# Gating one pair of heads at a time on GpSimd, and a later, piecewise split of the next weights

### What does this kernel compute?

```python
proj = jnp.einsum('bld,pd->blp', hidden_states, W_in)
gate = proj[..., :INTER]                       # INTER = 64 heads x 64
...
hbc = jax.nn.silu(xc + conv_b[None, :, None]).transpose(0, 2, 1)   # xc: causal 4-tap convolution
...
Y_diag = jnp.einsum('bhcls,bcshp->bclhp', scores * Lmat, xdt)
...
g = y * jax.nn.silu(gate)
gg = g.reshape(B, L, G, INTER // G)            # G = 8 groups
var = jnp.mean(gg * gg, axis=-1, keepdims=True)
gg = gg * lax.rsqrt(var + EPS)
out_norm = gg.reshape(B, L, INTER) * norm_weight
return jnp.einsum('bli,di->bld', out_norm, W_out)
```

### What was edited?

GpSimd gates one pair of one sequence (128x256) right after the pair before it, from q = 3 on, instead of one sequence (128x1024) at q = 5, 9, 13 and after the last q. The second half of the split of the next group's weights moves: ScalarE's high part from q = 3 to q = 12, GpSimd's low part from one operation at q = 3 to pieces of 2, 2 and 1 tiles at q = 13, 14 and 15. The raw weights come in two transfers, each with a semaphore of its own, and the second is issued late in the step. The last group's step keeps its gating.

```diff
+LATE_TILES = {13: (5, 7), 14: (7, 9), 15: (9, 10)}
...
-        w_loaded = sem("w_loaded")
+        w_loaded = [sem(f"w_loaded{k}") for k in range(2)]
...
-            sp.wait_ge(w_lo_done, 2)
-            sp.dma_start(w_raw[:, 0:NT * KT * P], w_in[1]).then_inc(w_loaded, 16)
+            def load_weights(n, part):
+                cols = slice(0, SPLIT_T * KT * P) if part == 0 else slice(SPLIT_T * KT * P, NT * KT * P)
+                sp.dma_start(w_raw[:, cols], w_in[n][:, cols]).then_inc(w_loaded[part], 16)
+
+            for part in range(2):
+                sp.wait_ge(w_lo_done, part + 1)
+                load_weights(1, part)
...
-                    sp.wait_ge(w_lo_done, 2 * g + 4)
-                    sp.dma_start(w_raw[:, 0:NT * KT * P], w_in[g + 2]).then_inc(w_loaded, 16)
+                    sp.wait_ge(w_lo_done, 2 * g + 3)
+                    load_weights(g + 2, 0)
...
                 for b in range(1, BATCH):
                     turn_cs(b)
+                    if b == 2 and weights:
+                        sp.wait_ge(w_lo_done, 2 * g + 4)
+                        load_weights(g + 2, 1)
...
-                    act.wait_ge(w_loaded, 16 * n)
+                    act.wait_ge(w_loaded[part], 16 * n)
...
-                    if q == 3:
+                    if q == 12:
                         split_hi(g + 1, 1)
...
+            def split_tiles(n, lo, hi):
+
+                if lo == SPLIT_T:
+                    pool.wait_ge(w_hi_done, 2 * n + 2)
+                ins = pool.tensor_tensor(w_lo[:, lo:hi, :, :].rearrange("p t k c -> p (t k c)"),
+                                         w_raw[:, lo * KT * P:hi * KT * P],
+                                         w_hi[:, lo:hi, :, :].rearrange("p t k c -> p (t k c)").bitcast(F32),
+                                         ALU.subtract)
+                if hi == NT:
+                    ins.then_inc(w_lo_done, 1)
+
+            def gate_pair(g, r):
+
+                b, p = r // PAIRS, r % PAIRS
+                pool.wait_ge(y_free, QS * g + r + 3)
+                if p == 0 and b % 2 == 0:
+                    pool.wait_ge(gate_done, GATE_U * g + XT * (b // 2 + 1))
+                ins = pool.tensor_tensor(y[Y_BUF[b]][:, p, :], y[Y_BUF[b]][:, p, :],
+                                         gate[:, p * TOK + b * SEQ:p * TOK + (b + 1) * SEQ], ALU.mult)
+                if p == PAIRS - 1:
+                    ins.then_inc(gated, 1)
...
                 for q in range(1, QS):
                     b = (q - 1) // PAIRS - 1
-                    if q == 3:
-                        split_lo(g + 1, 1)
-                    if b >= 0 and q % PAIRS == 1:
-                        gate_y(g, b)
+                    if q in LATE_TILES:
+                        split_tiles(g + 1, *LATE_TILES[q])
+                    if q >= 3:
+                        gate_pair(g, q - 3)
...
-                gate_y(g, BATCH - 1)
+                for r in range(QS - 3, QS):
+                    gate_pair(g, r)
                 sum_tiles(g, BATCH - 1)
```

More of the change, by code:

```diff
@@ L1474, in step, with gate_last @@
                 scale_out_weights(g + 1, 1 - k, turn + k)
-            def gate_pair(g, p):
+            def gate_last(g, p):
                 b = BATCH - 1
@@ L1494, in last_step @@
                 gate_y(g, 2)
-                gate_pair(g, 0)
+                gate_last(g, 0)
                 x1_root(1)
                 for p in range(1, PAIRS):
-                    gate_pair(g, p)
+                    gate_last(g, p)
                 last_root(2)
```

### Where does the old version spend its time?

One profiled execution on the slowest core, in us unless ns is written; L12 is line 12 of the kernel. 1 busy time (PEld: TensorE's weight loads), 2 busy tenths in 40 slices (PEclk: granted clock), 3 DMA queues, 4 the chain that ended last, 5 costly groups with the idle time before them and its releaser, 6 DMA issues.

```text
span 680.0 us, 10811 instructions
## 1 busy us (share of the span) xinstructions
PE 612.9 (90%) x3500; PEld 432.3 (64%) x3500; DVE 464.9 (68%) x761; ACT 396.5 (58%) x532; POOL 408.6 (60%) x273
## 2 busy tenths in 40 slices
PE   3888899998998899998998989998999899898966
PEld 1665567855785567855686557854786567665735
DVE  6896985299715976299725985299727985388535
ACT  4877546675476636676466646676467545634312
POOL 7268987378661976468761987368673976113401
PEclk9998999999998989999999999999999999999959
DMA  7220300020000300011000300021001004700001
GB/s 265 101 63 4 111 3 3 1 91 24 3 1 6 111 3 3 0 54 63 3 1 6 111 3 3 0 68 48 3 1 34 2 3 100 150 5 1 1 1 62
DMA packets 12696, 25.81 MB, mean 38 GB/s; under 512 B 6164, under 2 KB 9620, under 8 KB 11360
## 3 DMA queue, kind: packets, MB, share of 16 engines
q1 hardware_dynamic: 12352, 23.77, 11.5%
q10 hardware_dynamic: 288, 1.31, 0.5%
HBM read 22.21 MB, written 2.03 MB: 36 GB/s over the span
## 4 chain that ended last, share of the span: by engine, by line
PE 55%; DVE 28%; issue 9%; ACT 3%; POOL 2%; DMA 1%; DVEq 1%; SPq 0%; ACTq 0%; POOLq 0%
PE proj L461 17%; PE misc L552 15%; DVE mix_all L1053 8%; DVE conv L1024 7%; DVE y_all L1062 4%; PE lmat L461 4%; PE yps L523 4%; DVE xdt L1039 3%; PE yps L518 3%; PE misc L477 2%; PE proj L584 2%; PE lmat L502 2%; DVE score L1044 1%; DMA conv<-xT 1%; PE misc L533 1%
## 5 line engine op out<-in xcount | busy, mean ns | idle before, releaser
L1416 POOL TENSOR_TENSOR conv<-conv,shifted 128x506 f32<-128x506 f32 x96 | 159.9, 1669 | 119.8 <-DVE conv L1024 119.6
L1053 DVE TENSOR_TENSOR mix_all<-mix_all,score 128x768 f32<-128x768 f32 x112 | 135.0, 1205 | 54.1 <-ACT mix_all L881 53.4
L461 PE MATMUL proj<-x_hi,w_hi 128*128 128x512 f32 x264 | 117.0, 443 | 19.9 <-DVE conv L1024 17.8
L881 ACT ACTIVATE mix_all<-lmat 128x768 f32<-128x768 f32 x112 | 90.4, 807 | 65.4 <-PE lmat L504 64.9
L552 PE MATMUL misc<-wo_nw,y_all 128*128 128x256 f32 x448 | 106.1, 388 | 9.4 <-DVE score L1044 9.4
L1024 DVE SCALAR_TENSOR_TENSOR conv<-proj,taps,conv 128x510 f32<-128x510 f32 (+1 forms) x152 | 112.6, 741 | 2.7
L461 PE MATMUL proj<-x_hi,w_lo 128*128 128x512 f32 x264 | 104.5, 396 | 0.0
L837 ACT ACTIVATE conv<-proj,taps 128x512 f32<-128x512 f32 x76 | 59.2, 779 | 77.5 <-PE proj L461 77.3
L461 PE MATMUL proj<-x_lo,w_hi 128*128 128x512 f32 x264 | 103.9, 393 | 0.0
L552 PEld LDWEIGHTS misc<-wo_nw,y_all 128*128 128x128 f32 x448 | 84.5, 192 | 26.7 <-DVE score L1044 12.6
L1424 POOL TENSOR_TENSOR y_all<-y_all,gate 128x1024 f32<-128x1024 f32 x31 | 73.4, 2366 | 38.6 <-DVE y_all L1062 38.6
(11 more groups left out here) (207 smaller groups left out, 974.0 us busy)
## 6 DMA issues: line engine op xcount, KB each, us to landing
w_raw<-w_in SPq DMA_DIRECT2D x7, 1280.0 KB, 5.5
wo_raw<-w_out SPq DMA_DIRECT2D x8, 512.0 KB, 5.8
conv<-w_v SPq DMA_DIRECT2D x4, 512.0 KB, 8.3
w_raw<-w_o SPq DMA_DIRECT2D x4, 512.0 KB, 16.1
w_raw<-w_in ACTq DMA_DIRECT2D x2, 640.0 KB, 7.4
conv<-xT SPq DMA_DIRECT2D x2, 512.0 KB, 7.7
acc<-x_rows SPq DMA_DIRECT2D x1, 1024.0 KB, 7.3
cs_l<-cs_l_dram SPq DMA_DIRECT2D x64, 9.0 KB
```

Of the source, the lines that this page charges most:

```text
L461: mm = pe.matmul(unit_bank(n, u), lhsT=w[:, j, k, :], rhs=x[:, k, half * HALF:(half + 1) * HALF], start=(i == 0), stop=(i == len(parts) - 1))
L881: act.activation(mix_all[:, q % MIXES, :], pair, ACT.Exp, scale=-1.0).then_inc(exp_done, 1)
L1053: dve.tensor_tensor(mix[q % MIXES][:, :, :, :], mix[q % MIXES][:, :, :, :], score[b % 2][:, :].rearrange("p (c l) -> p c l", c=3).unsqueez ...
L1416: pool.tensor_tensor(dst, dst, src, ALU.add).then_inc(conv_done, 1)
```

### How fast was the old version?

| what | value |
|---|---|
| median of three executions | 686.92 us |
| the profiled execution's own time | 681.71 us |
| its span in the profile | 680.0 us |
| PE busy | 612.9 us (90%) |
| DVE busy | 464.9 us (68%) |
| ACT busy | 396.5 us (58%) |
| POOL busy | 408.6 us (60%) |
| gate multiplication on POOL, 128x1024 | x31, mean 2366 ns |
| mix multiplication on DVE, 128x768 | x112, mean 1205 ns |
| mean granted clock of TensorE | 0.98 |

### What was predicted before the run?

The prediction took VectorE, busy 22.79 of 23 us mid-step and partly waiting on GpSimd, to set the pace. Gains of 15 us mid-step and 4 for the clock, less 2, made 17 us: 670 us, 80% range 658 to 683.

### Faster or slower?

Run time went down by 1.0%.

The median went from 685.9 us to 677.4 us (four executions each); the ratio is 0.9897, with a 95% interval of 0.9865 to 0.9929. The kernel is faster by 1%, where 17 us (2.5%) were forecast and 670 us. The time lies in the forecast range. The gain does not reach the forecast: by the two medians it is 8.5 us, half of 17 us, and by the ratio it is 1.0% instead of 2.5%, less than half.

The account below looks back on a forecast made before the run.

Parts of the forecast that it names:

- The hold-up of the multiplication: Mid-step, VectorE's mix multiplication waits for a long GpSimd operation in progress: 1.85 or 1.93 us instead of 0.95.
- New collisions: Mid-step, shorter collisions of VectorE's multiplication with the cut GpSimd operations, put at 0.4 us a step.
- The gain in the middle of the step: Mid-step, three collisions (some 2.8 us of VectorE time) go; TensorE gives back 2.2 us, 15 us over seven steps.
- The term for the clock: Behind the mid-step stage, a smaller TensorE gap avoids part of the clock falls: 0.6 us a step, 4 us in all.
- the price of the late split: Longer gating, and a last split piece ending just ahead of its TensorE unit, cost 0.3 us a step, 2 us.
- the way to the other side: Last split piece queues behind tap addition and multiplication; TensorE waits about 3 us a step; about 695 us; over 1% slower: 0.06.
- 2.0 us a step for the longer gating: GpSimd's extra gating work per step, from 16 operations of 0.72 us instead of 4 of 2.37 us.
- What the late split was to buy: Moving the 3.63 us split to the last pairs removes one of three mid-step collisions, together some 2.8 us a step.

### Where the prediction was right and where it failed

**Main cause.** The kernel became faster because GpSimd's long gate operations no longer hold VectorE's mix multiplication up; with the gating by pairs alone it took 673.1 us, against 684.8 us before on the same chip, and the multiplication's summed time fell by as much (135.0 to 123.4 us). The other part of the change, the later and piecewise split of the next weights, costs time: alone it made the kernel slower, 693.1 us. Together they gave 677.4 us, 1% less than before.

**The hold-up of the multiplication was read rightly.** The prediction took the 1.85 and 1.93 us mix multiplications in the middle of a step, next to one of 0.95 us, as waits for a GpSimd operation in progress. Each of them ends about 0.8 us after GpSimd's operation does. With the gating cut alone, the multiplication that meets the split stays long (1.85 us), and the two in the middle that had met a gate take 0.97 and 0.98 us. New collisions came in too, as forecast: with the whole change the last multiplication of each step takes 1.51 us instead of 0.96, and in three of the seven steps two others take 1.5 us. VectorE's operations with one operand in PSUM are not stretched: the one that takes TensorE's product into `y` takes 472 ns on average before and after, and no more than 480 ns where it begins while a GpSimd operation is in progress. The Trainium skill, page "SBUF — State Buffer", section "SBUF: two separate sides", says that VectorE and GpSimd share one pair of ports as an exclusive lock, which a VectorE operation with two SBUF inputs takes part in against a GpSimd operation that reads SBUF, and that the one which comes second waits for the whole instruction of the first. The traces agree: the multiplication with two SBUF inputs waits (1.93 us instead of 0.95), the operation with one does not (472 ns in both kernels).

**The gain in the middle of the step was sized well.** 15 us were forecast for it and 4 us for the clock. The stretches from the first to the last of the 16 multiplications of a step (q = 0 to q = 15) became shorter by 15.9 us over seven steps: 2.1 to 2.7 us in five of them, 4.1 us in one, 0.2 us in the first. About 2 of the 15.9 us are the clock's, as the next paragraph shows, so the hold-ups themselves gave about 14 us, a little under the forecast.

**The term for the clock was read from too little.** The row with a granted clock of 0.57 for 4 us came from one step and was counted, in part, for seven. The same place in the kernel before, in three steps:

```profile
169.00:173.00 4.00, 3.95 (x18) 3.15 (x18) 2.90 (x5) 0.00 (x0) 3.92 (x5) 1.00 0.01 2
247.00:251.00 4.00, 3.82 (x10) 3.09 (x11) 3.03 (x6) 0.00 (x0) 3.92 (x5) 0.57 0.00 0
324.00:328.00 4.00, 3.97 (x18) 3.15 (x18) 2.90 (x5) 0.00 (x0) 3.92 (x5) 1.00 0.01 4
```

(The column before the last two is the clock.) Only one of the seven steps had the fall there; it is the one that gained 4.1 us, about 2 us more than the others. Over the span the mean clock went from 0.980 to 0.983. If every share of the clock that is not granted costs as much of the span, that is an estimated 13.6 us lost to it before and 11.5 us after: 2 us, not 4. But these are the two profiled executions. The median clock of seven other executions of the kernel before was 0.975 and that of four of the kernel after 0.9805, which makes 3.7 us by the same working. So the term came to 2 to 4 us, and the runs do not settle it.

**The step that failed is the price of the late split.** The prediction took 0.3 us a step, 2 us in all, for the longer gating and for the last piece, which was to end just ahead of the TensorE unit that needs it. It measured 1.7 us a step, 12.0 us in all. The piece ends too late for two reasons. GpSimd's tap addition, which stands ahead of it, starts 1.24 us after VectorE's taps are done (0.07 us before the change), because GpSimd still has a gate and a root ahead of it, which the piece before has pushed back. And the 256-column piece itself takes 1.44 us, where a 256-column gate operation that meets nothing takes 0.73 us, because it meets the last mix multiplication. TensorE stands still for 1.66 us. The prediction had named just this queue as the way to the other side, with 3 us a step, but had not added up what stood in it. Its 2.0 us a step for the longer gating was too small as well: at 895 ns on average instead of 720 the short operations cost GpSimd 4.7 us a step more.

**It is the order that makes the weights late.** With the last piece put ahead of that addition, and GpSimd busy for as long as before (435 against 437 us), the wait of TensorE for the weights vanished (11.5 us to none) and the kernel took 671.8 us. With the long gate operations put back and the late split kept, the wait stayed (12.2 us), so the many short operations are not needed for it. That they add nothing to it is not shown: in that run the wait came about in another way, through multiplications of 2.00 and 2.62 us that made VectorE's taps late. Of the 11.5 us only about half came back when the wait was taken away. TensorE, being earlier, then waited 3.0 us for the product to be taken into `y` and 1.8 us more for the taps, since the last multiplication of the step now met the addition (2.07 us); 7.6 us were left of the gain at this place. Another 3.0 us were lost in one step, at whose start the granted clock was 0.66 for 4 us behind a TensorE gap of 2.47 us. Whether that fall was chance is open.

**What the late split was to buy came, too.** The multiplication that had met the split fell from 1.85 to 0.95 us. That is 0.9 us a step at most, against 1.7 us paid at the end; the seven steps from first to last multiplication are 5.5 us shorter with the whole change than with gating by pairs alone.

**The two weight transfers** played no part that a trace shows: neither kernel waits for a transfer of weights in the steps, and the kernel with gating by pairs alone kept the two transfers and took 673.1 us. A kernel with one transfer was not tried.

### What carries over to other kernels?

When an instruction of one engine takes twice its usual time, look what GpSimd has in progress at its start, if the instruction is VectorE's and has two SBUF inputs. Cutting GpSimd's operation into pieces that fit VectorE's gaps can help even where the pieces cost more in sum: with the gates cut alone, a kernel with a longer sum of gate operations (103 us instead of 73) was 11.7 us faster. Before work is moved to just ahead of its consumer, add up everything that stands ahead of it in its engine's queue, with the collisions: what was "just ahead" on paper came 1.7 us late on the chip. A row of one step is multiplied by the number of steps only after the same place was read in the others.

### What did the runs show of the hardware that was not expected?

The same TensorE gap of about 1.35 us before the output projection stood in every step of the kernel before (9.4 us over 7), but only one of them had the lower clock behind it, a mean of 0.57 for 4 us, mostly at the 1.2 GHz level; the others stayed at 1.00. The same holds for the two longer TensorE gaps that every kernel has between steps: with the gating by pairs alone, gaps of 1.94 and 2.06 us left the clock at 1.00, while with the whole change a gap of 1.92 us was followed by 4 us at 0.57 and one of 1.97 us by none. So of two gaps of about one length one was followed by a fall and the other was not. Four executions of the kernel after had mean clocks of 0.978 to 0.986 and spans of 678.5 to 673.5 us.
